# Expert sums by accumulating DMA, Wv and Wo applied separately, gates turned in one matmul

## The edit

Six things change at once.

- GpSimd no longer adds into `acc`. A DMA of it copies the hidden state of the group to the output (issued by SyncE), and after each expert GpSimd issues a DMA that adds `tmp` to the output in DRAM, each after the one before has landed. The loops of SyncE and GpSimd are written out.
- Wv alone gives the values (128 columns for each tile of 85 tokens instead of 256). The weighting puts each head into its own 64 rows of the result, and after it Wo is applied (`project`), each half with its own evacuation before and after.
- The logits start on the first half of y; the order of the second half's split and of `dev2` on VectorE is swapped.
- The input matmuls of every slot go bank by bank (slot 0 waits for each half of y alone).
- The gates are turned by one matmul of 64 columns instead of eight of 8, to a 64x85 tile, whose copy and scratch in DRAM have that shape.
- The preparation of `wvo` goes.

```diff
-        gt_t = sb("gt_t", [E, T])
-        gate_dram = nc.dram_tensor("gate_scratch", (E, T), F32, kind="Internal").ap()
+        gt_t = sb("gt_t", [E * TILES, QC])
+        gate_dram = nc.dram_tensor("gate_scratch", (E * TILES, QC), F32, kind="Internal").ap()
...
+        o32 = qs
+        vp = gbc[0:QC, 0:NB * 2 * D]
+        probs = gbc[0:QC, NB * 2 * D:NB * (2 * D + 6 * QC)]
+        assert NB * (2 * D + 6 * QC) <= (E - 1) * T
...
+            def base(g):
+                sp.wait_ge(h2_ready, g + 1)
+                if g:
+                    sp.wait_ge(out_done, 16 * (E * (g - 1) + 1))
+                sp.dma_start(out[:, g * T:(g + 1) * T], ht[:, g * T:(g + 1) * T]).then_inc(base_done, 16)
 
             sp.wait_ge(conv_done, NP)
             sp.dma_start(staged[2], w2).then_inc(w_in[2], 16)
-            gates(0, later=False)
-            with sp.Fori(1, G - 1) as g:
-                store(g - 1)
-                gates(g)
-            store(G - 2)
-            gates(G - 1)
-            store(G - 1)
-            sp.wait_ge(out_done, 16 * G)
+            for g in range(G):
+                base(g)
+                gates(g, later=g > 0)
+            sp.wait_ge(base_done, 16 * G)
+            sp.wait_ge(out_done, 16 * E * G)
...
                     if e == 0:
-                        if later:
-                            pool.wait_ge(out_done, 16 * g)
-                        pool.tensor_tensor(two(acc), two(tmp[0]), tokens(g), ALU.add).then_inc(acc_step, 1)
-                    else:
-                        pool.wait_ge(acc_step, g * E + e)
-                        pool.tensor_tensor(acc, acc, tmp[e % 2], ALU.add).then_inc(acc_step, 1)
-                        if e == 1 and ahead:
-                            tokens_lo(g + 2)
-
-            weigh(0, later=False)
-            with pool.Fori(1, G - 2) as g:
-                weigh(g)
-            weigh(G - 2, ahead=False)
-            weigh(G - 1, ahead=False)
+                        pool.wait_ge(base_done, 16 * (g + 1))
+                    if e or later:
+                        pool.wait_ge(out_done, 16 * (g * E + e))
+                    pool.dma_start(out[:, g * T:(g + 1) * T], tmp[e % 2], accum_op=ALU.add).then_inc(out_done, 16)
+                    if e == 1 and ahead:
+                        tokens_lo(g + 2)
+
+            for g in range(G):
+                weigh(g, later=g > 0, ahead=g < G - 2)
...
-                nc.scalar.activation(vp[:, b * 512:(b + 1) * 512], hid_ps[b // 2][0:QC, b % 2, :],
+                nc.scalar.activation(vp[:, b * 2 * D:(b + 1) * 2 * D], hid_ps[b // 2][0:QC, b % 2, 0:2 * D],
                                      ACT.Copy).then_inc(vp_ready, 1)
...
+            def o_evac(g, j):
+
+                act.wait_ge(pv_ps, NB * g + 2 * (j + 1))
+                nc.scalar.activation(o32[:, j * TH:(j + 1) * TH], hid_ps[0][:, j, 0:TH], ACT.Identity,
+                                     bias=att_b[:, 2:3]).then_inc(o_ready, 1)
+
             def y_evac(g, j):
 
-                act.wait_ge(pv_ps, NB * g + 2 * (j + 1))
-                nc.scalar.activation(y32[:, j * TH:(j + 1) * TH], hid_ps[0][:, j, 0:TH], ACT.Identity,
-                                     bias=att_b[:, 2:3]).then_inc(y_ready, 1)
+                act.wait_ge(y_ps, 2 * g + j + 1)
+                nc.scalar.activation(y32[:, j * TH:(j + 1) * TH], hid_ps[1][:, j, 0:TH], ACT.Copy).then_inc(y_ready, 1)
 
             def attention(g, later, ahead):
                 for b in range(NB):
...
                 for b in range(NB):
                     exps(g, b)
                 nc.scalar.activation(primer[:, :], eps[0:1, 0:1], ACT.Gelu_apprx_tanh)
+                o_evac(g, 0)
                 y_evac(g, 0)
+                o_evac(g, 1)
                 y_evac(g, 1)
...
-                    for n, (x_part, w_part) in enumerate(((xh_h, wvo_h), (xh_l, wvo_h), (xh_h, wvo_l))):
-                        last = mm(hid_ps[b // 2][0:QC, b % 2, k * H * D:(k + 1) * H * D],
+                    for n, (x_part, w_part) in enumerate(((xh_h, wv_h), (xh_l, wv_h), (xh_h, wv_l))):
+                        last = mm(hid_ps[b // 2][0:QC, b % 2, k * D:(k + 1) * D],
                                   x_part[:, t * QC:(t + 1) * QC], w_part[:, :], start=(n == 0), stop=(n == 2))
...
-                        v0 = b * 512 + k * H * D + h * D
+                        v0 = b * 2 * D + k * D + h * DH
                         p0 = h * 3 * QC + k * TOK
                         y0 = (b % 2) * TOK
-                        last = mm(hid_ps[0][:, b // 2, y0 + k * QC:y0 + TOK], vp[:, v0:v0 + D],
-                                  pt[b % 2][0:QC, p0:p0 + TOK - k * QC],
-                                  start=(k == 0 and h == 0), stop=(k == 1 and h == H - 1))
+                        last = mm(hid_ps[0][h * DH:(h + 1) * DH, b // 2, y0 + k * QC:y0 + TOK], vp[:, v0:v0 + DH],
+                                  pt[b % 2][0:QC, p0:p0 + TOK - k * QC], start=(k == 0), stop=(k == 1))
                 last.then_inc(pv_ps, 1)
+
+            def project(g, j):
+
+                pe.wait_ge(o_ready, 2 * g + j + 1)
+                mm(hid_ps[1][:, j, 0:TH], wo_s, o32[:, j * TH:(j + 1) * TH], start=True, stop=True).then_inc(y_ps, 1)
 
             def gates(g, step):
                 if step == "turn":
                     pe.wait_ge(gate_step, 6 * (g + 1))
-                    for t in range(TILES):
-                        b, m = t // NB, t % NB
-                        last = tr(eo_ps[0:E, b, m * QC:(m + 1) * QC], gts[:, t * E:(t + 1) * E], ident[0:QC, 0:QC])
-                    last.then_inc(gt_ps, 1)
+                    mm(eo_ps[0:E * TILES, 0, 0:QC], gts[:, :], ident[0:QC, 0:QC], start=True, stop=True).then_inc(gt_ps, 1)
...
                 weigh(g, 2)
+                project(g, 0)
                 weigh(g, 3)
                 graph_of("mean2")
-
-                pe.wait_ge(y_ready, 2 * (g + 1))
+                project(g, 1)
+
                 pe.wait_ge(pt_ready, NB * (g + 1))
                 for t in range(TILES):
+                    if t % NB == 0:
+                        pe.wait_ge(y_ready, 2 * g + t // NB + 1)
                     last = mm(eo_ps[0:QC, 0, t * E:(t + 1) * E], y32[:, t * QC:(t + 1) * QC], gate_ws,
                               start=True, stop=True)
                 last.then_inc(logit_ps, 1)
...
             def experts_in(g, slot):
 
                 n = g * SLOTS + slot
-                if slot == 0:
-                    pe.wait_ge(yl_ready, 2 * (g + 1))
-                elif slot >= 2 and hi_on_act(slot - 2):
+                if slot >= 2 and hi_on_act(slot - 2):
                     pe.wait_ge(hhi_act, his(g, slot - 1))
                 elif slot >= 2:
                     pe.wait_ge(hid_ready, n - 1)
                 w = slice(slot * D, (slot + 1) * D)
-                for i, (lhs, rhs) in enumerate(((w1h, yh), (w1h, yl), (w1l, yh))):
-                    for j in range(2):
+                for j in range(2):
+                    if slot == 0:
+                        pe.wait_ge(yl_ready, 2 * g + j + 1)
+                    for i, (lhs, rhs) in enumerate(((w1h, yh), (w1h, yl), (w1l, yh))):
                         last = mm(hid_ps[slot % 2][:, j, 0:TH], lhs[:, w], rhs[:, j * TH:(j + 1) * TH],
                                   start=(i == 0), stop=(i == 2))
                 last.then_inc(hid_ps_ready, 1)
...
                 y_parts(g, 0)
-                y_parts(g, 1)
                 if ahead:
                     graph(g + 1, "dev2")
+                y_parts(g, 1)
...
-                v.tensor_tensor(gts[:, :].rearrange("p (t e) -> p t e", e=E), lge3,
+                v.tensor_tensor(gts[:, :].rearrange("p (e t) -> p t e", e=E), lge3,
                                 gm[:, 0:TILES].unsqueeze(2).broadcast_to([QC, TILES, E]),
                                 ALU.mult).then_inc(gate_step, 1)
 
...
                     dve.wait_ge(gt_ps, g + 1)
                     if later:
                         dve.wait_ge(gate_out, 16 * g)
-                    v.tensor_copy(two(gt_t[:, :]), halves(eo_ps)[0:E]).then_inc(gt_ready, 1)
+                    v.tensor_copy(gt_t[:, :], eo_ps[0:E * TILES, 0, 0:QC]).then_inc(gt_ready, 1)
...
-                if e >= 2:
-                    dve.wait_ge(acc_step, g * E + e - 1)
+                if e >= 2 or later:
+                    dve.wait_ge(out_done, 16 * (g * E + e - 1))
```

More of the change, by code:

```diff
@@ L77 @@
 PACK_A = {"gamma": SHIFTS * NP * NP, "conv_w": SHIFTS * D}
-PACK_B = {"beta": SHIFTS * NP * NP, "cols": 39, "scal": 28, "wp": 5 * D, "wv_t": D, "wo": D,
+PACK_B = {"beta": SHIFTS * NP * NP, "cols": 39, "scal": 28, "wp": 5 * D, "wv": D, "wo": D,
           "wqk": 2 * D, "gate_w": E, "gate_b": E, "b2": E}
@@ L117, in vit_tower @@
         gam, conv_w, beta, cols, scal = (packs[n] for n in ("gamma", "conv_w", "beta", "cols", "scal"))
-        wp_t, wv_t, wo_s, wqk_s = (packs[n] for n in ("wp", "wv_t", "wo", "wqk"))
```

(60 more changed lines are left out.)

## The program it belongs to

```python
hx = layernorm(h)
q, k, v = hx @ Wq, hx @ Wk, hx @ Wv            # 2 heads of 64
q, k = l2norm(q) * scale * qn_g, l2norm(k) * scale * kn_g
attn = softmax(where(causal, q @ k.T * dh ** -0.5, min))
y = concat_heads(attn @ v) @ Wo                # no residual here
gate = softmax(y @ gate_W + gate_b)            # 8 experts, all used
hid = gelu(einsum('bnd,edf->bnef', y, W1) + b1)   # 512 hidden each
eo = einsum('bnef,efd->bned', hid, W2) + b2
out = h + einsum('bned,bne->bnd', eo, gate)
```

## Baseline

| what | value |
|---|---|
| median of 3 runs | 1651.03 us (1650.84 to 1651.89) |
| profiled execution, its time | 1651.86 us |
| its span in the trace | 1649.7 us |
| TensorE (PE) busy | 1515.6 us, 92% of the span |
| VectorE (DVE) busy | 1327.7 us, 80% |
| ScalarE (ACT) busy | 1102.6 us, 67% |
| GpSimd (POOL) busy | 382.3 us, 23% |
| chain that ended last | PE 61%, DVE 25%, issue 8%, ACT 4% |

### Its profile

The page is one execution under the profiler, slowest core; times in us unless marked ns, Lnnn a source line. Parts: engine busy times, 40 slices in busy tenths (PEclk is TensorE's granted clock), DMA queues, the critical chain, the costliest instruction groups (busy, mean ns, idle before and its releaser), DMA issues.

```text
span 1649.7 us, 31405 instructions
## 1 busy us (share of the span) xinstructions
PE 1515.6 (92%) x10875; PEld 1067.9 (65%) x10875; DVE 1327.7 (80%) x2510; ACT 1102.6 (67%) x1849; POOL 382.3 (23%) x213
## 2 busy tenths in 40 slices
PE   6983499999999999999999999999999999999998
PEld 3542376767666676767676666767676767667665
DVE  7994369797978888797979787887878797878766
ACT  2331177777777777777777777777777777777766
POOL 5367002121221212021212112120303121120313
PEclk8995599999999999999999999999999999999979
DMA  5311010010201010200101010102001010101010
GB/s 184 129 48 77 0 67 3 17 61 9 68 8 68 4 72 0 77 0 21 56 8 68 8 68 8 68 0 77 0 29 47 8 68 8 68 8 69 10 69 9
DMA packets 14255, 68.88 MB, mean 42 GB/s; under 512 B 1808, under 2 KB 1808, under 8 KB 11664
## 3 DMA queue, kind: packets, MB, share of 16 engines
q1 hardware_dynamic: 13936, 67.71, 11.1%
q10 hardware_dynamic: 288, 0.77, 0.1%
HBM read 62.56 MB, written 5.92 MB: 42 GB/s over the span
## 4 chain that ended last, share of the span: by engine, by line
PE 61%; DVE 25%; issue 8%; ACT 4%; DVEq 1%; DMA 0%; POOL 0%; POOLq 0%
PE pair L887 18%; PE pair L870 17%; PE pair L669 7%; DVE area L1215 6%; PE pair L815 4%; PE pair L655 3%; DVE root_t L1057 3%; PE pair L773 2%; DVE area L1227 2%; PE pair L788 2%; PE pair L744 2%; ACT area L563 2%; DVE area L1008 2%; PE pair L803 2%; DVE area L1137 2%
## 5 line engine op out<-in xcount | busy, mean ns | idle before, releaser
L1215 DVE TENSOR_TENSOR area<-area 128x680 f16<-128x680 f32 x512 | 516.5, 1014 | 94.2 <-ACT area L568 85.1
L563 ACT ACTIVATE area<-pair,pack_b_sb 128x680 f32<-128x680 f32 x512 | 422.6, 828 | 251.9 <-PE pair L870 249.6
L887 PE MATMUL pair<-area,ws 128*128 128x340 f16 x3072 | 529.0, 307 | 36.4 <-DVE area L1227 32.1
L870 PE MATMUL pair<-area,ws 128*128 128x340 f16 x3072 | 528.7, 308 | 0.0
L887 PEld LDWEIGHTS pair<-area,ws 128*128 128x128 f16 x3072 | 286.3, 97 | 194.7 <-DVE area L1227 61.2
L870 PEld LDWEIGHTS pair<-area,ws 128*128 128x128 f16 x3072 | 297.8, 98 | 143.9
L402 POOL TENSOR_TENSOR area<-area 128x680 f32<-128x680 f32 x112 | 229.1, 2045 | 627.4 <-DVE area L1227 627.4
L568 ACT ACTIVATE area<-pair,pack_b_sb 128x680 f16<-128x680 f32 x384 | 316.2, 823 | 0.0
L399 POOL TENSOR_TENSOR area<-area,ht 128x680 f32<-128x680 f32 x16 | 32.4, 2027 | 538.5 <-DVE area L1227 538.5
L1227 DVE SCALAR_TENSOR_TENSOR area<-pair,pack_b_sb,area 128x340 f32<-128x340 f32 x256 | 133.8, 564 | 26.0 <-PE pair L887 26.0
L534 ACT ACTIVATE area<-pair,nbias,root 85x85 f32<-85x85 f32 (+1 forms) x256 | 112.4, 462 | 17.2 <-DVE nbias L1125 17.2
(11 more groups left out here) (184 smaller groups left out, 1764.3 us busy)
## 6 DMA issues: line engine op xcount, KB each, us to landing
area<-gate_scratch SPq DMA_DIRECT2D x16, 1360.0 KB, 9.9
area<-gate_scratch SPq DMA_DIRECT2D x16, 1020.0 KB, 7.2
area<-cells SPq DMA_DIRECT2D x14, 448.0 KB, 3.5
area<-gate_scratch SPq DMA_DIRECT2D x16, 340.0 KB, 4.3
tower_out<-area SPq DMA_DIRECT2D x16, 340.0 KB, 2.3
area<-cells SPq DMA_DIRECT2D x13, 416.0 KB, 4.2
area<-w SPq DMA_DIRECT2D x1, 2048.0 KB, 10.2
pack_b_sb<-pack_b SPq DMA_DIRECT2D x1, 1044.0 KB, 9.8
```

What stands on the lines that cost most here:

```text
L563: nc.scalar.activation(two(hid[slot % NHID]), halves(hid_ps[slot % 2]), ACT.Gelu_apprx_tanh, bias=col(COL_B1 + slot)).then_inc(hid_ready, 1)
L870: last = mm(hid_ps[slot % 2][:, j, 0:TH], lhs[:, w], rhs[:, j * TH:(j + 1) * TH], start=(i == 0), stop=(i == 2))
L887: last = mm(eo_ps[:, j, 0:TH], lhs[:, w], rhs[:, j * TH:(j + 1) * TH], start=(m % CH == 0 and i == 0), stop=(m % CH == CH - 1 and i == 2))
L1215: v.tensor_tensor(hl[slot % NPART], hid[slot % NHID], hh[slot % NPART], ALU.subtract).then_inc(hlo_ready, 1)
```

## Timing with the edit

New time over old: 0.9769, so faster.

The kernel after takes 1613.34 us, median of 4 runs (1609.75 to 1615.64), against 1650.97 us for the kernel before on the same chip. The ratio is 0.9769, 95% interval 0.9747 to 0.9791: 37.6 us or 2.3% faster.

What follows compares the result with a forecast made beforehand. TensorE's own work and its wait for VectorE's weighing were taken to bound the repeated stage. Per group, -1.0 - 0.4 - 1.0 - 0.8 + 1.34 + 0.4 = -1.5 us, times 16 -24 us, gave 1627 us, range 1600 to 1654 us.

Steps and rivals of the forecast that it cites:

- GpSimd's additions: Expert sums: without eight additions per group on GpSimd the weighing comes sooner, returning 1.0 of 2.2 us of TensorE's waiting.
- the gates' turn: Gates: eight turns, estimated at about 0.08 us each, become one matmul, saving 0.4 us a group.
- TensorE and its wait for the weighing bound the stage: Repeated stage: TensorE's own work and its wait for VectorE's weighing, about 2.2 us a group, are what counts.
- The values: Value passes, 24 per group: streaming 128 instead of 256 columns saves 1.0 us a group.
- Attention's tail: Attention's end, per group: 0.8 us saved by the weighting, 1.34 us added by projection, 0.4 us by its evacuations.
- the weighting: Attention's weighting of the values: half the columns loaded saves 0.8 us a group, counted for the last two images only.
- the projection by Wo: Attention, after the weighting: two float32 products of 340 columns add 1.34 us a group.
- its evacuations: Chain ScalarE, TensorE, ScalarE ahead of the second half of logits and slot 0: adds 0.4 us, halves hiding most.
- the two heads overlap: Condition in attention's weighting: if the heads overlap, with half the columns loaded, it saves 0.3 to 0.55 us an image.
- Wv and Wo together: Values and attention's tail as one sum: a saving of 0.06 us a group by the forecast's terms.
- The rival that the accumulating transfers are too slow: Expert sums: transfers outlast four slots (about 7 us), delaying weighing and TensorE; +1 us a group, 1667 us; slower had 0.13.

## Review

### Why the prediction was right in direction and range, and short in its terms

The measured 1613.34 us lie inside 1600 to 1654 us, but the forecast of 1627 us, 1.5 us a group, was well short of the 2.71 us a group that the change gave. The additions, the turn, and Wv and Wo each gave more than forecast, so no error hid another; the wide range held them.

**The main cause of the outcome is that GpSimd's additions are gone, and with them the standstill of VectorE that they caused.** It is about half of the gain: with the accumulating DMAs in place of the additions, and nothing else changed but the loops around them, the kernel took 1633.58 us against 1652.75 us for the kernel before on that chip, 19.2 of the 37.6 us. The rest came from Wv and Wo apart (9.6 us alone) and from the gates' turn (10.9 us alone). With additions put back into the kernel after, on zeros and with nobody waiting for them, each starting as the weighing ends, it took 1630.04 us, 16.7 us more. So nearly all of the gain of this part is the additions' own disturbance, and not a wait of the weighing for the running sum; in the trace of before the weighing never waited for GpSimd. The mechanism: VectorE's subtraction of two SBUF operands stands while GpSimd adds (2.01 us instead of 0.87 us, and 3.16 us across two instructions of GpSimd in a row). That delays the weighing, and TensorE, which may not write the bank before it is weighed, waited 2.3 us a group before and 0.8 us after. The Trainium skill, page "SBUF — State Buffer", section "Who interferes with whom", says that a VectorE instruction with two SBUF inputs contends with a GpSimd instruction that reads SBUF. The traces agree: the subtraction goes from a mean of 1016 to 864 ns when the additions go, and the weighing, one of whose inputs lies in PSUM, stays at 564 to 565 ns.

Point by point:

- **That TensorE and its wait for the weighing bound the stage** was right; both fell, and the time with them.
- **GpSimd's additions, forecast at 1.0 us a group**: the mechanism was right and the size too small, 1.32 us a group. The forecast took 1.0 us of a wait of 2.2 us as recoverable; the wait fell by 1.5 us. The wait itself was set a little low, as 30.3 us were divided by 14 groups: the stretch holds 210 of the 256 weighing instructions, which is 13.1 groups and 2.3 us.
- **The values, forecast at 1.0 us**: the stretch with them lost 1.14 us. The six passes of an image's values took 0.65 us before and 0.34 us after, so 0.11 and just under 0.06 us a pass, where 0.12 and 0.07 to 0.08 us had been assumed. That the passes before followed their weight loads was a misreading: the loads last 119 ns each in both kernels.
- **The gates' turn, forecast at 0.4 us, was by share the worst sized single term**: alone it gave 0.74 us a group, 10.9 us in all. The forecast counted TensorE's passes only, at 0.08 us each, a figure that was an estimate without a row; they went from 0.59 us to 0.30 us. It left out VectorE's copy of the turned gates, for which TensorE waited 0.26 us a group: it had 8 partitions of 680 elements and took 854 ns, and with 64 partitions of 85 it takes 233 ns. TensorE's wait for the roots of the normalisation, a little later in the group, fell by 0.10 us (8.3 us in 13 groups to 7.5 us in 14 with the turn alone). These three make 0.65 us; the remaining 0.1 us were not traced to a row.
- **Attention's tail was forecast as 0.8 us saved by the weighting, 1.34 us for the projection by Wo and 0.4 us for its evacuations, +0.94 us in all**; the stretch from the scores to the first slot grew by 0.64 us. From start to start of TensorE's blocks: the last two images' weighting went from 2.10 to 1.18 us (0.92 us saved), the two projections took 0.77 and 0.58 us (1.35 us), and the mean and the logits behind them, where the evacuation chain would show, took 0.23 us more. The first two images gave nothing, as forecast: their weighting lost 0.83 us, but the blocks around it grew by 0.80 us, 0.33 us of that a wait for the third image's turned probabilities. So the chain was set too dear by 0.2 us and the weighting's gain too low by 0.1 us.
- **That the two heads overlap** was a condition of the forecast, and the numbers bear it out at least in part. Eight passes of one image in 0.59 us are 0.074 us each for 85 or 170 columns, while eight float32 passes of 340 columns take 2.45 us, 0.31 us each; by that an estimate for the 127 columns of the average pass is 0.11 us. The Trainium skill, page "TensorEngine Tiling (Array Packing)", section "When to Use Tiling", has a stationary operand of up to 64 columns as the case for twofold column tiling, and the trace agrees: with 64 instead of 128 columns loaded, one image's weighting is busy 0.66 us instead of 1.13 us.
- **Wv and Wo together** were worth 0.06 us a group (1.0 - 0.94) by the forecast's terms. Alone, with the orders that go with them, they gave 0.58 us, 1643.11 us against 1652.75 us. Of the 0.52 us between, 0.14 us lie in the values and 0.30 us in the tail; the last 0.08 us were not found in a stretch.
- **The rival that the accumulating transfers are too slow** did not come in the repeated stage: a transfer of 340 KB landed 4.6 us after its issue, within an expert's four slots of about 7 us, and TensorE's longest wait behind the weighing was 0.4 us. It shows only at the end of the kernel, where the last DMA waits for the one before it and the tail behind the last weighing is 2.2 us longer (4.4 to 6.6 us).

Summed up, the forecast's terms gave 1.46 us a group. They were short by 0.32 us (additions), 0.34 us (turn) and 0.52 us (Wv and Wo), 1.18 us in all; 1.46 + 1.18 = 2.64 us is what the three parts brought alone, and the whole brought 2.71 us. 16 x 2.71 us would be 43 us. The median shows 37.6 us; in the profiled execution 3.5 us of the gain went in the prologue, at a lower granted clock (0.58 against 0.63 from 120 to 180 us), and 1.2 us behind the last group's gates.

### What to carry to other kernels

Before work is given to GpSimd because it is idle, look at what VectorE runs beside it: the price of an addition of 2 us there was VectorE's standstill. Over 128 additions that nobody waited for, it was 16.7 us where each began 0.1 us after VectorE's weighing ended, and 46 us (1658.96 us) where each began 0.9 us after it, behind the issue of the DMA. Where an instruction has a mean well above its fastest duration, find what runs beside the slow ones; here that difference was on the path of a third engine, TensorE. When a small operation is re-laid, count its consumer as well: shortening the copy of the turned gates gave 0.26 us a group, nearly as much as the matmuls (0.29 us).

### What the runs showed of the hardware that was not expected

- A VectorE subtraction (128x680) that began during an addition of GpSimd did not end between two GpSimd instructions in a row, but 0.73 us after the second: 3.16 us instead of 0.87 us.
- The issue of an accumulating DMA kept GpSimd busy for 0.86 us and did not stretch VectorE's subtraction beside it (0.87 us): all 512 subtractions of the kernel after took 847 to 869 ns, where before the longest took 2289 ns.
- VectorE's integer step of the roots, 85x32, one SBUF input and a scalar, had a mean of 1447 ns before and 170 ns after. In before it began at 800.36 us, 0.27 us into an addition of GpSimd for the graph step (128x680, 1.69 us), so an instruction with a single SBUF tensor can be held up too. This was no gain of the change: that GpSimd instruction stays, and in after it holds the next step of the roots, 1.41 us instead of 0.19 us.
- GpSimd is held up as well: in before an addition to the running sum that began ahead of VectorE's subtraction took 1.63 us, one that began 0.16 us into a subtraction took 2.17 us, and the longest took 2.96 us.
- A copy of 680 elements on 8 partitions took 854 ns, the same values on 64 partitions 233 ns.
